# Mask added by TensorE matmuls, and z and z2 turned by block transposes and transfers through DRAM

## What was changed

The mask term is split once, by GpSimd, into three f32r parts that are written to DRAM and read back as three rows in each of TensorE's four row groups. Four matmuls a slot, with ones as the stationary side, add it to the scores in the banks, and VectorE's addition falls away. For z from sequence 12 on, and for z2 up to sequence 27, VectorE transposes blocks of 32 x 32, one transfer puts the tile into DRAM and four read it back, so that the tile is turned; the turned tile lies in SBUF, and ScalarE and VectorE take it from there. TensorE's transposes of these are left out. The z of these sequences is normalised one slot earlier than before. Weighing now waits for the division of y two slots before, instead of the modulation. ScalarE does exponentials 2 ahead of the copy of k. In the diff, ZD is 12.

```diff
+        z_blocks = sb("z_blocks", [P, HPT, KT, HD])
+        z_dram = nc.dram_tensor("z_dram", [P, D], F32)
...
-        mask_row = [sb(f"mask_row{i}", [P, GB, P]) for i in (0, 1)]
+        mask_parts = [sb(f"mask_parts{i}", [P, GT], F32R) for i in (0, 1)]
+        mask_dram = nc.dram_tensor("mask_parts_dram", [3, SEQS, P], F32)
+        ones = sb("ones", [P, P], F32R)
...
-        z2 = late[:, 0:GB, :]
+        z2_blocks = late[:, 0, :].rearrange("p (c k n) -> p c k n", c=HPT, k=KT)
+        z2_turns = [late[:, i, :].rearrange("p (a k n) -> p a k n", a=GB, k=KT) for i in (1, 2)]
+        z2_dram = nc.dram_tensor("z2_dram", [P, D], F32)
+        z_turns = [sb("z_turns", [P, HPT, KT, HD])[:, :, :, :], late[:, 3, :].rearrange("p (a k n) -> p a k n", a=GB, k=KT)]
...
             def load_x(m):
-                if m >= GB:
+                if GB <= m < GB + ZD:
                     sp.wait_ge(z_turned, m - GB + 1)
+                elif m >= GB + ZD:
+                    sp.wait_ge(z_blocked, m - GB - ZD + 1)
                 sp.dma_start(z[:, m % GB, :], x[m]).then_inc(x_in[m % GB], 16)
...
-            def load_mask_row(g):
-                if g >= 2:
-                    sp.wait_ge(mask_added, HPT * KT * (g - 1))
-                sp.dma_start(mask_row[g % 2][:, :, :], mask[GB * g:GB * (g + 1), :].partition_broadcast(P)).then_inc(mask_in[g % 2], 16)
+            def load_mask_parts(g):
+                if g == 1:
+                    sp.wait_ge(mask_put, 16)
+                else:
+                    sp.wait_ge(score_done, KT * (g - 1))
+                for h in range(HPT):
+                    sp.dma_start(mask_parts[g % 2][HD * h:HD * h + 3, :].bitcast(F32),
+                                 mask_dram[:, GB * g:GB * (g + 1), :].rearrange("i b n -> i (b n)")).then_inc(mask_in[g % 2], 16)
...
+            def put_z(m):
+                sp.wait_ge(z_blocked, m - ZD + 1)
+                if m > ZD:
+                    sp.wait_ge(z_moved, 64 * (m - ZD))
+                sp.dma_start(z_dram[:, :], z_blocks[:, :, :, :].rearrange("p c k n -> p (c k n)")).then_inc(z_put, 16)
+            def move_z(m):
+                if m >= ZD + 2:
+                    sp.wait_ge(zT_done, m - 1)
+                sp.wait_ge(z_put, 16 * (m - ZD + 1))
+                for c in range(HPT):
+                    sp.dma_start(z_turns[m % 2][HD * c:HD * (c + 1), :, :, :].rearrange("p a k n -> p a (k n)"),
+                                 z_dram[:, :].rearrange("(a i) (c e) -> c i a e", a=GB, c=HPT)[c]).then_inc(z_moved, 16)
+            def put_z2(n):
+                sp.wait_ge(z2_blocked, n + 1)
+                if n > 0:
+                    sp.wait_ge(z2_moved, 64 * n)
+                sp.dma_start(z2_dram[:, :], z2_blocks.rearrange("p c k n -> p (c k n)")).then_inc(z2_put, 16)
+            def move_z2(n):
+                if n >= 2:
+                    sp.wait_ge(u_done, n - 1)
+                sp.wait_ge(z2_put, 16 * (n + 1))
+                for c in range(HPT):
+                    sp.dma_start(z2_turns[n % 2][HD * c:HD * (c + 1), :, :, :].rearrange("p a k n -> p a (k n)"),
+                                 z2_dram[:, :].rearrange("(a i) (c e) -> c i a e", a=GB, c=HPT)[c]).then_inc(z2_moved, 16)
...
+                if 0 <= s - 4 < SEQS - GB:
+                    put_z2(s - 4)
+                if ZD <= s + 7 < SEQS:
+                    put_z(s + 7)
+                if 0 <= s - 4 < SEQS - GB:
+                    move_z2(s - 4)
+                if ZD <= s + 7 < SEQS:
+                    move_z(s + 7)
...
             def turn_z2(n, bank):
                 pe.wait_ge(z2_done, n + 1)
-                turn_tiles(bank, z2, n % GB).then_inc(z2_turned, 1)
+                turn_tiles(bank, y[(n // GB) % 2], n % GB).then_inc(z2_turned, 1)
...
                     for h in range(HPT):
                         rows = slice(HD * h, HD * (h + 1))
-                        last = mm(score[h][:, cols], q_T[rows, cols], k_T[rows, cols], start=True, stop=True,
-                                  tile_position=(HD * h, 0))
+                        mm(score[h][:, cols], q_T[rows, cols], k_T[rows, cols], start=(b == 0), stop=False,
+                           tile_position=(HD * h, 0), skip_group_check=True)
+                g = s // KT
+                if s == 0:
+                    pe.wait_ge(mask_first, 64)
+                elif s % KT == 0:
+                    pe.wait_ge(mask_in[g % 2], 64 * ((g + 1) // 2))
+                for h in range(HPT):
+                    rows = slice(HD * h, HD * h + 3)
+                    last = mm(score[h][:, :], ones[rows, :], mask_parts[g % 2][rows, :], start=False, stop=True,
+                              tile_position=(HD * h, 0), skip_group_check=True)
                 last.then_inc(score_done, 1)
...
                 if within(s - 1):
-                    if s >= 6:
-                        pe.wait_ge(u_done, s - 5)
+                    if s >= 2:
+                        pe.wait_ge(y_done, s - 1)
                     weigh(s - 1)
-                if within(s + 5):
+                if s + 5 < ZD:
                     pe.wait_ge(probsT_done, HPT * s) if s > 0 else pe.wait_ge(zT_done, GB + 1)
                     turn_z(s + 5, bank_t)
...
-                if within(s - 5):
-                    pe.wait_ge(y_done, s)
-                    turn_z2(s - 5, bank_y)
...
+            def keep_moved_z(m):
+                sc.wait_ge(k_done, GB * (m // GB - 1))
+                sc.wait_ge(v_done, GB * (m // GB - 1))
+                sc.wait_ge(z_moved, 64 * (m - ZD + 1))
+                at = slice((m % GB) * TOK, (m % GB + 1) * TOK)
+                act_fn(zT_hi[(m // GB) % 2][:, :, at].rearrange("p k (a n) -> p k a n", a=GB), z_turns[m % 2].rearrange("p a k n -> p k a n"),
                        ACT.Copy).then_inc(zhi_done, 1)
...
                     exponentials(s, 1)
+                    exponentials(s, 2)
                 if within(s + 1):
                     keep_k(s + 1)
-                if within(s):
-                    exponentials(s, 2)
...
+            def split_mask():
+                rows = slice(C_MASK, C_MASK + SEQS)
+                term, rest = mask_terms[rows, 0, :], mask_terms[rows, 1, :]
+                hi, mid, lo = (mask_split[rows, i, :] for i in range(3))
+                pool.wait_ge(rstd1_done, GB)
+                pool.wait_ge(vec_in, 8 * 16)
+                nc.gpsimd.tensor_scalar(term, vec_rows[rows, :], -1.0, MASKED, ALU.add, ALU.mult).then_inc(mask_step, 1)
+                pool.wait_ge(mask_step, 1)
+                nc.gpsimd.tensor_copy(hi, term).then_inc(mask_step, 1)
+                pool.wait_ge(mask_step, 2)
+                nc.gpsimd.tensor_tensor(rest, term, hi.bitcast(F32), ALU.subtract).then_inc(mask_step, 1)
+                pool.wait_ge(mask_step, 3)
+                nc.gpsimd.tensor_copy(mid, rest).then_inc(mask_step, 1)
+                pool.wait_ge(mask_step, 4)
+                nc.gpsimd.tensor_tensor(lo, rest, mid.bitcast(F32), ALU.subtract).then_inc(mask_step, 1)
+                pool.wait_ge(mask_step, 5)
+                nc.gpsimd.dma_start(mask_dram[:, :, :].rearrange("i s n -> s i n"), mask_split[rows, :, :].bitcast(F32)).then_inc(mask_put, 16)
+                pool.wait_ge(mask_put, 16)
+                for h in range(HPT):
+                    nc.gpsimd.dma_start(mask_parts[0][HD * h:HD * h + 3, :].bitcast(F32),
+                                        mask_dram[:, 0:GB, :].rearrange("i b n -> i (b n)")).then_inc(mask_first, 16)
...
+            def block_z(m):
+                ve.wait_ge(z_done, m + 1)
+                if m > ZD:
+                    ve.wait_ge(z_put, 16 * (m - ZD))
+                V.transpose(z_blocks[:, :, :, :].rearrange("p c k n -> p k c n"), z[:, m % GB, :].rearrange("p (k c n) -> p k c n", k=KT, c=HPT)).then_inc(z_blocked, 1)
+            def split_moved_z(m):
+                ve.wait_ge(zhi_done, m + 1)
+                at = slice((m % GB) * TOK, (m % GB + 1) * TOK)
+                par = (m // GB) % 2
+                V.tensor_tensor(zT_lo[par][:, :, at].rearrange("p k (a n) -> p k a n", a=GB), z_turns[m % 2].rearrange("p a k n -> p k a n"),
+                                zT_hi[par][:, :, at].bitcast(F32).rearrange("p k (a n) -> p k a n", a=GB), ALU.subtract).then_inc(zT_done, 1)
...
-                V.tensor_tensor(score[h][:, :], score[h][:, :], mask_row[g % 2][:, :, :].rearrange("p b n -> p (b n)"),
-                                ALU.add).then_inc(mask_added, 1)
-                ve.wait_ge(mask_added, HPT * s + h + 1)
...
+            def block_z2(n):
+                ve.wait_ge(z2_done, n + 1)
+                if n > 0:
+                    ve.wait_ge(z2_put, 16 * n)
+                V.transpose(z2_blocks.rearrange("p c k n -> p k c n"), y[(n // GB) % 2][:, n % GB, :].rearrange("p (k c n) -> p k c n", k=KT, c=HPT)).then_inc(z2_blocked, 1)
+            def modulate_moved(n):
+                ve.wait_ge(z2_moved, 64 * (n + 1))
```

(78 more changed lines are left out.)

## The computation

```python
H = 16   # x is (32, 128, 512), src_mask (32, 128)
xn = layer_norm(x, norm_w, norm_b)
q = (xn @ q_w + q_b).reshape(Bx, Tx, H, -1)
k = (xn @ k_w + k_b).reshape(Bx, Tx, H, -1)
att = jnp.einsum('bnhl,bmhl->bnmh', q, k)
mask = src_mask.reshape(Bx, 1, Tx, 1)
att = att + (1.0 - mask) * -1000000.0
att = jax.nn.softmax(att, axis=2)
v = ((xn @ v_w + v_b) * src_mask[:, :, None]).reshape(Bx, Tx, H, -1)
y = jnp.einsum('bnmh,bmhl->bnhl', att, v).reshape(Bx, Tx, Dx)
e = jax.nn.silu(emb) @ emb_w + emb_b
scale, shift = jnp.split(e[:, None, :], 2, axis=2)
h = layer_norm(y, sb_norm_w, sb_norm_b) * (1.0 + scale) + shift
h = jax.nn.silu(h) @ out_w + out_b
return x + h
```

## Where the time went without the edit

| | before |
|---|---|
| median of 3 runs | 591.12 us |
| profiled execution's own time | 590.55 us |
| its span in the trace | 588.7 us |
| TensorE busy | 554.9 us (94%) |
| TensorE weight loads busy | 438.2 us (74%) |
| VectorE busy | 474.6 us (81%) |
| ScalarE busy | 347.3 us (59%) |
| GpSimd busy | 153.9 us (26%) |
| mean granted TensorE clock | 0.997 |
| DMA | 37.13 MB, 63 GB/s |
| VectorE adds the mask, 128 times | 88.5 us, 691 ns each |

### One profiled run, no edit

One profiled execution on the slowest core, in us unless ns is written; L12 is line 12 of the kernel. 1 busy time (PEld: TensorE's weight loads), 2 busy tenths in 40 slices (PEclk: granted clock), 3 DMA queues, 4 the chain that ended last, 5 costly groups with the idle time before them and its releaser, 6 DMA issues.

```text
span 588.7 us, 12223 instructions
## 1 busy us (share of the span) xinstructions
PE 554.9 (94%) x4579; PEld 438.2 (74%) x4579; DVE 474.6 (81%) x1048; ACT 347.3 (59%) x1301; POOL 153.9 (26%) x147
## 2 busy tenths in 40 slices
PE   2998989899999999999999999999999999998676
PEld 2676766678787887887888887888877887887454
DVE  5676788888888888988888888988888877888694
ACT  2716576666566656766565656765665656677521
POOL 1031101113333321333333222323333212312235
PEclk9999999999999999999999999999999999999999
DMA  8740321010110211121111211121111100011113
GB/s 245 270 157 19 134 75 62 19 37 19 55 55 20 73 55 55 45 65 55 55 34 41 72 55 56 37 72 55 38 37 55 37 24 33 19 55 37 54 37 107
DMA packets 19867, 37.13 MB, mean 63 GB/s; under 512 B 2049, under 2 KB 2113, under 8 KB 19809
## 3 DMA queue, kind: packets, MB, share of 16 engines
q1 hardware_dynamic: 19696, 36.31, 18.8%
q10 hardware_dynamic: 112, 0.03, 0.0%
HBM read 27.95 MB, written 8.39 MB: 62 GB/s over the span
## 4 chain that ended last, share of the span: by engine, by line
PE 91%; DVE 3%; ACT 3%; DMA 1%; POOL 1%; issue 1%; ACTq 0%
PE bank_b L245 30%; PE bank_a L245 29%; PE bank_t L311 10%; PE score L303 6%; PE bank_y L322 5%; PE bank_t L282 3%; PE bank_y L329 2%; PE bank_y L282 2%; DMA yT<-in_mask_BxS_ff_dram 1%; ACT probs L506 1%; PE bank_a L382 1%; PE bank_t L245 1%; POOL res L620 1%; POOL zT_lo L624 1%; PE bank_y L245 0%
## 5 line engine op out<-in xcount | busy, mean ns | idle before, releaser
L506 ACT ACTIVATE probs<-score,neg_max 128x128 f32<-128x128 f32 x512 | 180.0, 377 | 8.5 <-DVE neg_max L709 8.5
L506 ACT ACTIVATION_READ_ACCUMULATOR probs<-score,neg_max 128x1 f32 x512 | 111.6, 218 | 0.0
L607 POOL TENSOR_TENSOR rstd<-var,minus_half 128x1 f32<-128x1 f32 (+1 forms) x37 | 24.7, 667 | 260.6 <-DVE var L682 207.2
L709 DVE TENSOR_REDUCE neg_max<-score 128x4 f32<-128x512 f32 x128 | 88.5, 692 | 4.4
L706 DVE TENSOR_TENSOR score<-score,mask_row 128x512 f32<-128x512 f32 x128 | 88.5, 691 | 2.0 <-PE score L303 2.0
L311 PE MATMUL bank_t<-ident,probs 128*128 128x128 f32 x512 | 79.1, 277 | 8.7 <-ACT probs L506 6.6
L311 PEld LDWEIGHTS bank_t<-ident,probs 128*128 128x128 f32 x512 | 60.1, 140 | 28.4 <-DVE probsT L714 10.4
L612 POOL TENSOR_TENSOR v<-v,mask_tab 128x512 f32<-128x512 f32 x32 | 42.1, 1315 | 124.4 <-DVE v L698 124.4
L714 DVE COPY probsT<-bank_t 128x512 f32<-128x512 f32 x64 | 44.2, 690 | 28.7 <-PE bank_t L311 28.7
L524 ACT ACTIVATE hT_hi<-late 128x512 fp32r<-128x512 f32 x30 | 19.0, 632 | 76.2 <-DVE late L753 76.2
L512 ACT ACTIVATE probsT<-bank_t 128x512 f32<-128x512 f32 x64 | 37.9, 593 | 35.6 <-PE bank_t L311 35.6
(11 more groups left out here) (151 smaller groups left out, 1147.5 us busy)
## 6 DMA issues: line engine op xcount, KB each, us to landing
z<-in_x_dram SPq DMA_DIRECT2D x32, 256.0 KB, 2.7
res<-in_x_dram SPq DMA_DIRECT2D x32, 256.0 KB, 2.9
out_dram<-res SPq DMA_DIRECT2D x32, 256.0 KB, 2.0
late<-in_L_cond_emb_w_dram SPq DMA_DIRECT2D x2, 2048.0 KB, 7.7
mask_row<-in_mask_BxS_ff_dram SPq DMA_DIRECT2D x8, 256.0 KB, 3.8
y<-in_L_cond_q_w_dram SPq DMA_DIRECT2D x4, 256.0 KB, 7.9
v<-in_L_cond_k_w_dram SPq DMA_DIRECT2D x4, 256.0 KB, 6.9
late<-in_L_cond_v_w_dram SPq DMA_DIRECT2D x4, 256.0 KB, 7.5
```

What stands on the lines that cost most here:

```text
L506: last = act_fn(probs[h][:, cols], score[h][:, cols], ACT.Exp, bias=neg_max[:, s % 2, c:c + 1], accum_out=exp_sum[:, s % 2, c:c + 1])
L709: V.tensor_reduce(neg_max[:, s % 2, h * GB:(h + 1) * GB], score[h][:, :].rearrange("p (b n) -> p b n", b=GB), axis=AX_X, op=ALU.max, negat ...
```

## Measured

New time over old: 0.9761, so faster.

The changed kernel takes 576.75 us (median of 4 runs, 575.33 to 578.13) against 591.33 us before: a ratio of 0.9761, with a 95% interval of 0.9737 to 0.9785, or 14.6 us less. The profiled execution took 577.51 us, with a span of 575.6 us (588.7 us before).

A forecast was written before the change was run, and what follows sets the result against it. The prediction took TensorE to bound the kernel and summed 10.2 us for the mask, less 8.2 us for z and 12.3 us for z2, to -10.3 us: 581 us, range 576 to 589 us.

The forecast's parts named there:

- TensorE bounds the slots: Whole kernel: TensorE makes up 91% of the chain of waits, so only its list of work counts in steady slots.
- The turn of z, 0.41 us for 20 sequences, 8.2 us: TensorE's transposes of z from sequence 12 on: removing them saves 0.41 us each, 8.2 us in all.
- The turn of z2, 0.44 us for 28 sequences, 12.3 us: TensorE's transposes of z2: removing them saves 0.35 us plus a shorter matmul behind, together 0.44 us, 12.3 us in all.
- The mask, 0.32 us a slot, 10.2 us: Four added mask matmuls a slot on TensorE: one pass with the switch of type, 0.32 us, 10.2 us for 32 slots.
- the rival that would have ended at about 603 us: Mask matmuls run one after another, 1.0 us a slot, 32 us in all; chance of slower 0.14.
- The order of the exponentials: Earlier exponentials on ScalarE should shave some of the 4.8 us TensorE waits for ScalarE; no size in the sum.
- VectorE's relief is worth nothing: VectorE loses the mask additions, 0.69 us, four a slot, and gains two block transposes, both off the path.
- Startup loses a little: Before the first scores, at 34 us: the mask's two trips through DRAM may cost a little; no size given.
- The transfers are in time: DRAM transfers have most of a 16.7 us slot for z2, two for z; DMA 14 to 16% busy, no wait expected.

## Looking back

### Why the prediction was right, and where its sum was off

The forecast was 581 us, 10.3 us less; measured were 576.75 us, 14.6 us less, inside the range of 576 to 589 us and near its lower end. **The main cause is that TensorE, which sets the time, was rid of its transposes of z2 (28 sequences, worth 11.8 us when put back) and z (20 sequences, worth 7.0 us); with these gone, the exponentials in the new order and the mask still added by VectorE, the kernel took 569.86 us against 591.33 us before. Moving the mask onto TensorE took 6.9 us of that back.** The place near the lower end of the range comes from the mask, priced too high, and from two gains that the sum did not hold, the exponentials and the end; a slower start took part of that away.

**TensorE bounds the slots: right.** It is 91% of the chain before and after. In the steady slots the time moved with TensorE's list alone. The four combinations, by the distance of the starts of two slots' scores in the trace (all but the first have the new order of the exponentials):

| kernel | steady slot, us | time, us | VectorE busy, us |
|---|---|---|---|
| before | 16.67 | 591.33 | 474.6 |
| mask on TensorE, z and z2 turned by it | 16.92 | 595.54 | 388.2 |
| the change | 16.07 | 576.75 | 408.3 |
| z and z2 through DRAM, mask on VectorE | 15.83 | 569.86 | 493.0 |

The kernel with most VectorE work is the fastest, and the one with least is the slowest.

**What the clock hides in these times.** TensorE's mean granted clock differs from one execution to the next. Of the changed kernel's four, the two at 0.988 took 577.51 and 578.13 us, the two at 0.991 took 575.98 and 575.33 us. Against the latter, and at 0.991 too, z back on TensorE costs 8.1 us (two executions), the old order of the exponentials 2.8 us (five), and the mask on VectorE saves 5.6 us (two). The first two agree better than the medians do with the slots (20 x 0.40 us, and 2.9 us in three early slots); where in an execution the clock was lost is known for the profiled ones alone.

**The turn of z, 0.41 us for 20 sequences, 8.2 us: right.** With z back on TensorE the steady slots took 16.47 us, 0.40 us more, and the kernel 583.78 us, 7.0 us more.

**The turn of z2, 0.44 us for 28 sequences, 12.3 us: right.** It was read as 0.35 us for the transposes and 0.09 us by which the matmul behind them is held up. With z2 back on TensorE as well, the slots took 16.92 us, 0.45 us more, and the kernel 595.54 us, 11.8 us more.

**The mask, 0.32 us a slot, 10.2 us: this step missed, too high by 2.5 us.** It was reckoned as one pass of 0.23 us and 0.09 us for a switch of type. The transposes behind the scores are fp32 like the scores, and an f32r matmul stands behind them in either kernel. Between the two, the mask cost 0.24 us a slot (16.07 against 15.83 us), 7.7 us over 32 slots, and no extra for a switch showed; with z and z2 on TensorE the same difference was 0.25 us (16.92 against 16.67 us). That the four matmuls count as one was right. The prediction had read it off the scores, 16 matmuls in 32 records of 128 columns in 1.17 us. With the mask matmuls issued twice, the slots grew by 0.22 us only, and the kernel took 583.56 us. Had the four run one after another, the rival that would have ended at about 603 us, four more would have cost 4 x 0.23 = 0.92 us a slot. The Trainium skill, "TensorE: Matmul & The Clock Gate", section "Part 3: Packing small matmuls — row/col tiling", says that matmuls at different row tiles run at the same time. By that rule the four cost far less than four in turn; the trace agrees, with 0.24 us for four and 0.23 us for four more.

**The order of the exponentials: named, but left out of the sum.** ScalarE does the third head's exponentials ahead of the copy of k, and the forecast said that this "should shave some of" the 4.8 us that TensorE waits for ScalarE. With the order put back the kernel took 578.42 us, 1.7 us more, and its slots 0, 2 and 5 were 2.9 us longer, with the wait for ScalarE at 7.0 us, about what it was before the change (6.6 us). In these slots the output projection has not begun, so TensorE has nothing to do between the last matmul of k and the third group of transposes.

**VectorE's relief is worth nothing: right in the steady slots, not at the end and not in one early slot.** At the last slot TensorE runs short of work, and before the change the chain runs through the additions and the maxima by turns:

```profile
542.66 0.71 DVE score L706
543.37 0.02 issue
543.39 0.69 DVE neg_max L709
544.08 0.62 DVE score L706
```

From the start of the scores of slot 31 to the end, all kernels with the mask on TensorE take 46.5 to 46.9 us, and the two with it on VectorE 47.9 and 48.0 us. So this part of the change gives about 1.2 us there, against 7.7 us that it costs in the slots. It gives about as much in slot 6, the first with an output projection: with the turns through DRAM and the mask still on VectorE, TensorE was held up there by 1.2 us for results of ScalarE and VectorE, and the slot took 17.55 us against 16.63 us in the changed kernel.

**Startup loses a little: right in direction, and larger in the profiled execution.** The first scores begin at 36.80 us instead of 34.38 us. The small vectors land 0.7 us later (10.36 against 9.65 us), and the 12 matmuls of the first projection of q take 4.46 us instead of 2.92 us. Ahead of them TensorE had stood idle:

```profile
19.39 0.83 PE L416 MATMUL score<-probs,v 128*128 128x1 f32 x6 [0.98 <-ACT v L610]
```

TensorE's clock in one-microsecond stretches of the kernel after (the columns: stretch, length, busy times of PE, PEld, DVE, ACT and POOL, then granted clock, DMA share and GB/s):

```profile
19.00:20.00 1.00, 0.60 (x6) 0.61 (x6) 0.80 (x2) 1.00 (x3) 1.00 (x3) 1.00 1.05 387
20.00:21.00 1.00, 1.00 (x8) 0.85 (x8) 0.52 (x2) 1.00 (x2) 0.59 (x2) 0.87 1.06 389
21.00:22.00 1.00, 1.00 (x4) 0.81 (x3) 1.00 (x3) 1.00 (x3) 0.00 (x0) 0.50 1.05 387
...
25.00:26.00 1.00, 1.00 (x9) 0.96 (x9) 1.00 (x3) 0.69 (x1) 0.00 (x0) 1.00 0.00 0
```

A granted clock of 0.50 is the lower of the two levels, 1.2 GHz. Of the five profiled kernels with the mask on TensorE, all stood idle at this place, for 0.76 to 1.55 us, and two lost the clock behind it: this one, and the one that issues the mask matmuls twice. The one with only z put back stood idle for 1.40 us, kept a clock of 1.00 and took 2.90 us for these matmuls. The two kernels with the mask on VectorE show neither the wait nor the loss. So the loss, 1.5 us here, does not come each time, but whether the mask's path makes it more likely stays open.

Among the profiled executions with the mask on TensorE the first scores begin between 34.95 and 37.18 us; before the change they begin at 34.38 us, and with the turns through DRAM alone at 34.06 us. In the three that kept the clock the first scores thus begin 0.6 to 1.3 us later than without the mask on TensorE. Nearly all of that is the landing of the small vectors, at 10.06 to 10.50 us in these three as against 9.65 and 8.97 us: from there to the first scores it is 24.9 us with the mask on TensorE, and 24.7 and 25.1 us without. Why they land later stays open.

**The transfers are in time: right.** They need 2 us for each of two steps and have most of a slot; no wait of TensorE for them shows, though DMA's share doubled from 0.16 to 0.31.

Together, in spans: -8.2 for z, -12.3 for z2 and +7.7 for the mask, about -2.8 us for the order, -1.1 us at the end and +2.4 us at the start give -14.3 us, against -13.1 us in the two spans. This sum counts what falls into the end twice, the last two turns of z2 (0.9 us) and the last mask (0.2 us). Counted once they leave -13.6 us, and the other 0.5 us stay open.

### What to carry to other kernels

Where one engine sets the time, price each item on its list by the distance of starts, and take off it only what another engine or DMA can do with slack: transposes whose result is wanted a slot later could go by way of DRAM, at 2 us a step, and cost TensorE nothing. Do not move work onto that engine because another one is relieved of more: 2.8 us a slot off VectorE were worth nothing in the steady slots, and four matmuls onto TensorE cost their full 0.24 us in each. When a change has several parts, time them apart; here the part that loses was hidden by the one that wins. And compare executions of like granted clock before reading a difference of 1 or 2 us.

### What the runs showed of the hardware that was not expected

A group of four f32r mask matmuls between fp32 scores and fp32 transposes cost 0.23 to 0.24 us and showed no extra for the change of type, where the f32r matmul behind fp32 transposes is held 0.09 us longer (0.32 against 0.23 us). VectorE's transpose of a 128x512 fp32 tile in 32x32 blocks, with a rearranged view, took 0.71 us, hardly more than a copy of that size (0.69 us). The reading back in 512-byte rows took no longer than the contiguous writing: 1.9 us for 64 KB each, four at a time, against 2.0 us for 256 KB.
